# Four stages of an audio tower kernel: unrolled experts, an unrolled first MLP, 128-row products, and local attention as one stage

**Trace summary.** The page is one execution under the profiler, slowest core; times in us unless marked ns, Lnnn a source line. Parts: engine busy times, 40 slices in busy tenths (PEclk is TensorE's granted clock), DMA queues, the critical chain, the costliest instruction groups (busy, mean ns, idle before and its releaser), DMA issues. The chain is left out here.

```text
span 8079.3 us, 205168 instructions
## 1 busy us (share of the span) xinstructions
PE 6033.6 (75%) x88426; PEld 4094.9 (51%) x88426; DVE 4768.1 (59%) x10343; ACT 2857.9 (35%) x5107; POOL 84.6 (1%) x162
## 2 busy tenths in 40 slices
PE   4977777775678875137676778888888888888798
PEld 3346665664678874125322335444444444444476
DVE  4862323224988872731587866666666666666643
ACT  2433332331000002001465335454454554554444
POOL 0000000000000000000000000000000000000000
PEclk9985555555788985656677989999999999999899
DMA  0221121111110000100000000000000000000000
GB/s 28 94 77 43 34 49 34 39 30 57 46 39 24 16 13 1 54 14 0 1 1 5 8 1 2 2 2 2 2 2 2 2 2 2 2 2 2 10 1 9
DMA packets 136044, 152.43 MB, mean 19 GB/s; under 512 B 30902, under 2 KB 116078, under 8 KB 135022
## 3 DMA queue, kind: packets, MB, share of 16 engines
q1 hardware_dynamic: 133791, 137.45, 6.2%
q10 hardware_dynamic: 1359, 1.95, 0.1%
HBM read 77.06 MB, written 62.50 MB: 17 GB/s over the span
## 5 line engine op out<-in xcount | busy, mean ns | idle before, releaser
L2628 PE MATMUL ps<-pal_onehot,pal_gram 128*92 128x465 f32 (+1 forms) x1536 | 781.4, 591 | 81.7 <-DVE pal_onehot L3040 81.4
L2796 ACT ACTIVATE pal_rext<-ps 92x465 f32<-92x465 f32 (+1 forms) x768 | 424.6, 553 | 704.6 <-PE ps L2628 704.6
L3040 DVE TENSOR_SCALAR pal_onehot<-ps,pal_key_sb 92x465 f32<-92x465 f32 (+1 forms) x768 | 520.8, 690 | 233.1 <-PE ps L2620 232.5
L2648 PE MATMUL ps<-pal_rel,pal_w_sb 128*128 128x450 f32 (+1 forms) x768 | 442.5, 661 | 185.7 <-DVE pal_rel L2988 185.7
L2638 PEld LDWEIGHTS ps<-pal_onehot,pal_rext 128*51 128x51 f32 x15872 | 440.0, 136 | 218.1 <-issue 93.5
L2638 PE MATMUL ps<-pal_onehot,pal_rext 128*51 128x45 f32 x15872 | 480.5, 226 | 53.0 <-ACT pal_rext L2796 37.4
L856 DVE TENSOR_TENSOR fs_share<-ps,fs_mask 128x384 f32<-128x384 f32 x64 | 30.1, 534 | 703.5 <-PE ps L645 703.5
L1068 PE MATMUL ps<-fr_terms,ident 123*123 123x192 f32 x2304 | 433.6, 352 | 0.0
L1072 PE MATMUL ps<-fr_terms,ident 123*123 123x192 f32 (+1 forms) x1560 | 332.9, 373 | 126.4 <-DVE fr_terms L1188 126.1
L1068 PEld LDWEIGHTS ps<-fr_terms,ident 123*123 123x123 f32 x2304 | 427.1, 206 | 0.0
L2806 ACT ACTIVATE pal_act<-ps,pal_b1s 128x450 f32<-128x450 f32 (+1 forms) x384 | 249.0, 648 | 468.2 <-PE ps L2648 466.0
(11 more groups left out here) (493 smaller groups left out, 12121.2 us busy)
## 6 DMA issues: line engine op xcount, KB each, us to landing
fw_fields<-fw_made SPq DMA_DIRECT2D x64, 460.0 KB
fs_xq<-fw_fields SPq DMA_DIRECT2D x32, 368.0 KB, 5.3
fr_z<-fw_z SPq DMA_DIRECT2D x32, 184.5 KB
fr_state<-fw_r SPq DMA_DIRECT2D x16, 369.0 KB
fs_xr<-fw_fields SPq DMA_DIRECT2D x32, 184.0 KB, 5.1
fs_xv<-fw_fields SPq DMA_DIRECT2D x32, 184.0 KB, 3.7
fs_xw<-fw_fields SPq DMA_DIRECT2D x32, 184.0 KB, 3.0
fw_r<-fs_r SPq DMA_DIRECT2D x64, 92.0 KB
```

Source lines behind the costliest of these rows:

```text
L2628: nc.tensor.matmul(ps[0:T, GATHER_AT[j % 2]:GATHER_AT[j % 2] + (u1 - u0) * KM], gram[:, :], onehot[:, h, u0 * KM:u1 * KM], start=True, sto ...
L2648: nc.tensor.matmul(ps[:, HIDDEN_AT[s % 2]:HIDDEN_AT[s % 2] + wide], w1[:, :], rel[:, s % 2, 0:wide], start=True, stop=True).then_inc(hidde ...
L2796: nc.scalar.activation(rext[0:T, h, u0:u1, 0:KM], ps[0:T, GATHER_AT[j % 2]:GATHER_AT[j % 2] + (u1 - u0) * KM].rearrange("t (s k) -> t s k" ...
L3040: nc.vector.tensor_scalar(onehot[0:T, h, u0 * KM:u1 * KM], ps[0:T, SPREAD_AT[j % 2]:SPREAD_AT[j % 2] + (u1 - u0) * KM], key[:, 0:1], None, ...
```

**Starting point.**

| | before |
|---|---|
| median of 3 runs | 8082.32 us (8081.27 to 8090.06) |
| the profiled execution | 8081.05 us, span 8079.3 us |
| mean granted clock | 0.811 |
| given phase: first and last product start | 174.8 and 500.3 us |
| first MLP: first clear, first and last hidden product | 3051.4, 3068.8 and 3217.7 us |
| local attention: first clear, first head product, first clear of the projection, last addition | 3257.1, 3322.7, 3483.2 and 3557.2 us |
| top-1 experts: first clear, last addition | 3581.5 and 3912.8 us |

**Task.**

```python
# given phase: normalised tokens times one wide weight matrix, then features of it
qkv = jnp.einsum('sbd,ed->sbe', o, slow_W)

# first MLP, on the tokens with the highest ratings only
weights = (jnp.einsum('bsd,do->bso', x, wr) + br)[..., 0]
_, idx = jax.lax.top_k(weights, k)
h = jax.nn.gelu(jnp.einsum('bkd,dh->bkh', sel, w1) + b1)
y = (jnp.einsum('bkh,hd->bkd', h, w2) + b2) * w_sel[..., None]

# local attention: windows of 8 tokens, shifted by 4, 8 heads
qkv = win @ qkv_w + qkv_b
scores = jnp.einsum('whqd,whkd->whqk', q, k) * scale + bias
attn = jnp.einsum('whqk,whkd->whqd', jax.nn.softmax(scores, axis=-1), v)
out = attn @ proj_w + proj_b

# top-1 experts: one of 32 small MLPs for each token
idx = jnp.argmax(xf @ router_w.T + router_b, axis=-1)
h = jax.nn.relu(jnp.einsum('nd,ndh->nh', xf, jnp.take(W1, idx, axis=0)) + jnp.take(b1, idx, axis=0))
out = jax.nn.relu(jnp.einsum('nh,nhd->nd', h, jnp.take(W2, idx, axis=0)) + jnp.take(b2, idx, axis=0))
```

**Modification.** Four edits. In the given phase the turned tokens of each sequence get a place of 128 rows, the other half cleared to zero, and each product takes all 128 rows of the weights. The first MLP, local attention and the top-1 experts no longer use the staging copy and the hardware loop: they are unrolled, TensorE turns a group ahead of its use, and waits are on single groups. In the MLP the bias of the output is added on VectorE, the loop no longer waits for the ranking, and the addition to the stream is made in pieces. In local attention the three stages become one, in which the heads of a tile begin when its groups are stored, and the projection of a tile when its heads are stored. In the experts the choice for the next group is made one group ahead, and relu works by quarters of the hidden layer.

```diff
@@ the given phase
-        oT = ctx.enter_context(nc.sbuf_tensor("fw_oT", [128, 2, T], F32))
+        oT = ctx.enter_context(nc.sbuf_tensor("fw_oT", [128, 2, 2, T], F32))
...
+            nc.gpsimd.memset(oT[:, :, :, :], 0.0).then_inc(zeroed, 1)
...
-                        ins = nc.tensor.matmul(ps[0:T, at:at + b - a], oT[u * D:(u + 1) * D, i % 2, :], w[u * D:(u + 1) * D, a:b], start=True, stop=True)
+                        ins = nc.tensor.matmul(ps[0:T, at:at + b - a], oT[:, i % 2, u, :], w[:, a:b], start=True, stop=True)
...
-                nc.scalar.activation(oT[:, i % 2, :], ps[0:128, TURN:TURN + T], ACT.Copy).then_inc(oT_ready, 1)
+                for u in range(2):
+                    own = slice(u * D, (u + 1) * D)
+                    ins = nc.scalar.activation(oT[own, i % 2, u, :], ps[own, TURN:TURN + T], ACT.Copy)
+                ins.then_inc(oT_ready, 1)
@@ the first MLP, TensorE and VectorE
+            for n in range(NG):
+                if n + 1 < NG:
+                    turn_x(n + 1)
+                if n == 1:
+                    pe.wait_ge(rating_ready, 1)
+                    nc.tensor.transpose(ps[0:B, R_BANK:R_BANK + T], rated[:, :], m.ident[0:T, 0:T]).then_inc(rating_turned, 1)
+                if n == WHEN - 1:
+                    pe.wait_ge(kept_ready, 1)
+                    nc.tensor.transpose(ps[0:T, R_BANK:R_BANK + B], keptT[:, :], m.ident[0:B, 0:B]).then_inc(kept_turned, 1)
+                if n + 1 < NG:
+                    hidden(n + 1)
+                output(n)
...
+            for n in range(WHEN, NG):
+                take(n)
+                finish(n - WHEN)
+            for n in range(NG - WHEN, NG):
+                finish(n)
@@ local attention, SyncE and VectorE
+            for n in products[0]:
+                store(n)
             sp.wait_ge(padded, 16)
+            load_rows(0)
+            for n in products[1]:
+                store(n)
+            load_rows(1)
...
+            for i in range(3, tiles):
+                load_rows(i)
+                load_out(i - 2)
+            load_out(tiles - 2)
+            load_out(tiles - 1)
...
+            for i in range(tiles):
+                attend(i)
+                if i >= 3:
+                    add_results(i - 3)
+            for i in range(tiles - 3, tiles):
+                add_results(i)
@@ the top-1 experts, TensorE
+            turn_x(0)
+            rate(0)
+            turn_chosen(0)
+            for n in range(NG):
+                if n + 1 < NG:
+                    turn_x(n + 1)
+                pe.wait_ge(far_ready, n + 1)
+                hidden(n, 0)
+                hidden(n, 1)
+                if n + 1 < NG:
+                    rate(n + 1)
+                hidden(n, 2)
+                hidden(n, 3)
+                if n + 1 < NG:
+                    turn_chosen(n + 1)
+                output(n)
```

More of the change, by code:

```diff
@@ L1289, in depth_ffn @@
         steps = ctx.enter_context(nc.semaphore("mod_steps"))
-        t = Turned(nc, m, ctx, "mod")
         block = ctx.block()
         ps = m.ps
+        X_BANK, H_BANK, Y_BANK, R_BANK = 0, 512, 1536, 3584
+        NY = 4
+        RANKS = range(0, KEPT, 8)
+        WHEN = 9
         @block.gpsimd
         def _(pool):
[L1296 to L1299, removed]
+            nc.gpsimd.memset(xT[D:ROWS_PE, :, :], 0.0).then_inc(cleared, 1)
         @block.vector
@@ L1319, in _ @@
                 step(nc.vector.match_replace(left[:, :], top[:, :], left[:, :], GONE))
+                take(r + 1)
             nc.vector.scalar_tensor_tensor(keptT[:, :], left[:, :], GONE, ratingT[:, :], ALU.is_equal, ALU.mult).then_inc(kept_ready, 1)
+            for n in range(len(RANKS) + 1, WHEN):
+                take(n)
             dve.wait_ge(kept_turned, 1)
[L1323 to L1330, removed]
@@ new lines, in turn_x, with hidden @@
+            def turn_x(n):
+                if n >= 1:
+                    pe.wait_ge(x_ready, n)
+                for q in range(G):
+                    at = (n * G + q) * D
+                    ins = nc.tensor.transpose(ps[0:D, X_BANK + q * T:X_BANK + (q + 1) * T], m.xn[:, at:at + D], m.ident[0:T, 0:T])
+                ins.then_inc(x_turned, 1)
+            def hidden(n):
+                pe.wait_ge(x_ready, n + 1)
+                if n >= 1:
+                    pe.wait_ge(act_ready, n)
+                for k in range(2):
+                    ins = nc.tensor.matmul(ps[:, H_BANK + 512 * k:H_BANK + 512 * k + GT], w1[:, k * 128:(k + 1) * 128], xT[:, n % 2, :], start=True, stop=True)
+                ins.then_inc(hidden_ready, 1)
@@ new lines, in output @@
+            def output(n):
+                pe.wait_ge(act_ready, n + 1)
+                if n >= NY:
+                    pe.wait_ge(y_read, n - NY + 1)
+                for q in range(G):
+                    at = Y_BANK + n % NY * 512 + q * D
+                    for k in range(2):
+                        ins = nc.tensor.matmul(ps[0:T, at:at + D], g[:, n % 2, k, q * T:(q + 1) * T], w2[:, k * D:(k + 1) * D], start=(k == 0), stop=(k == 1))
+                ins.then_inc(y_ready, 1)
+            pe.wait_ge(weights, early.loaded)
@@ L1364, in _, with copy_x @@
         @block.scalar
         def _(act):
-            act.sem_inc(act_ready, 1)
-            act.wait_ge(weights, early.loaded)
[L1369 to L1379, removed]
+            def copy_x(n):
+                act.wait_ge(x_turned, n + 1)
+                if n >= 2:
+                    act.wait_ge(hidden_ready, n - 1)
+                nc.scalar.activation(xT[0:D, n % 2, :], ps[0:D, X_BANK:X_BANK + GT], ACT.Copy).then_inc(x_ready, 1)
@@ new lines, in gelu @@
+            def gelu(n):
+                act.wait_ge(hidden_ready, n + 1)
+                if n >= 2:
+                    act.wait_ge(y_ready, n - 1)
+                for k in range(2):
+                    ins = nc.scalar.activation(g[:, n % 2, k, :], ps[:, H_BANK + 512 * k:H_BANK + 512 * k + GT], ACT.Gelu_apprx_tanh, bias=b1[:, k:k + 1])
+                ins.then_inc(act_ready, 1)
+            act.wait_ge(weights, early.loaded)
+            act.wait_ge(cleared, 1)
+            copy_x(0)
+            for n in range(NG):
+                if n + 1 < NG:
+                    copy_x(n + 1)
+                gelu(n)
@@ L1414, in _, with store, load_rows @@
         @block.sync
         def _(sp):
+            def store(n):
+                sp.wait_ge(qkv_ready, n + 1)
+                for to, source in stored_parts(n):
+                    sp.dma_start(to, source).then_inc(qkv_stored[n], 16)
+            def load_rows(i):
+                for n in products[i]:
+                    sp.wait_ge(qkv_stored[n], 32)
+                if i >= 2:
+                    sp.wait_ge(out_ready, i - 1)
+                sp.dma_start(rows[:, i % 2, :], qkv_rows[i * 128:(i + 1) * 128, :]).then_inc(rows_loaded[i % 2], 16)
@@ new lines, in load_out @@
+            def load_out(i):
+                for k in range(i + 1):
+                    sp.wait_ge(out_stored[k], 16)
+                for n in results[i]:
+                    sp.wait_ge(x_turned, n + 1)
+                    own = slice(n * G, (n + 1) * G)
+                    sp.dma_start(x3[SHIFT:T, own], out_dram[own, 0:T - SHIFT, :].rearrange("b t d -> t b d")).then_inc(o_loaded[i], 16)
+                    sp.dma_start(x3[0:SHIFT, own], out_dram[own, TP - SHIFT:TP, :].rearrange("b t d -> t b d")).then_inc(o_loaded[i], 16)
@@ L1416, in _ @@
             sp.dma_start(w[:, :], c["winp_w"]).then_inc(weights, 16)
+            sp.dma_start(wo[:, :], c["wino_w"]).then_inc(weights, 16)
             sp.dma_start(qkv_dram[:, T - SHIFT:TP - SHIFT, :], c["win_w"][D:D + 1, :].unsqueeze(1).broadcast_to([B, TP - T, 3 * D])).then_inc(padded, 16)
[L1419 to L1426, removed]
@@ L1427, in _ @@
-            sp.wait_ge(stored[0], 16 * NG + 1)
-            sp.wait_ge(stored[1], 16 * NG + 1)
-            sp.wait_ge(padded, 16)
+            sp.dma_start(bias[:, :], c["win_bias"].broadcast_to([128, SC])).then_inc(bias_loaded, 16)
+            for n in products[0]:
+                store(n)
+            sp.wait_ge(padded, 16)
+            load_rows(0)
+            for n in products[1]:
+                store(n)
+            load_rows(1)
+            for i in range(2, 4):
+                for n in products[i]:
+                    store(n)
@@ L1431, in _ @@
+            load_rows(2)
+            load_out(0)
+            for i in range(4, tiles):
+                for n in products[i]:
+                    store(n)
+            for i in range(3, tiles):
[3 more added lines that the diff above has]
+            load_out(tiles - 1)
         @block.gpsimd
         def _(pool):
[L1433 to L1436, removed]
+            nc.gpsimd.memset(xT[D:ROWS_PE, :, :], 0.0).then_inc(cleared, 1)
@@ L1438, in _, with turn @@
+            pool.wait_ge(cleared, 1)
+            nc.gpsimd.memset(xT[D:D + 1, :, :], 1.0).then_inc(cleared, 1)
+            pool.wait_ge(cleared, 2)
```

(187 more changed lines are left out.)

387 lines of the change are left out of this document (127 added, 260 removed).

**Effect.** New time over old: 0.9608, so faster.

| | before | after |
|---|---|---|
| median of 3 runs | 8082.32 us | 7767.54 us (7766.03 to 7768.90) |
| the profiled execution, span | 8079.3 us | 7765.8 us |
| start of the first MLP | 3051.4 us | 3055.9 us |
| first MLP | 181.8 us | 99.7 us |
| local attention | 300.6 us | 209.6 us |

The ratio is 0.9608, with a 95% interval of 0.9586 to 0.9630: 3.9% faster. Each stage is taken from its first clear on GpSimd (in the first MLP from its first VectorE product) to its last addition, and its length is good to about 0.1 us. The layer norms between the stages last as long as before, 24 us each. The three stages are 82.1 + 91.0 + 160.6 = 333.7 us shorter; 4.5 us come back ahead of them and 15.6 us behind them, in code that the change doesn't touch.

What follows compares the result with a forecast made beforehand. VectorE was taken to set the pace in the given phase, the other three stages to be chains through several engines with little overlap. Gains of 3 + 150 + 50 + 87 = 290 us gave about 7790 us, between 7715 and 7875 us.

Steps and rivals of the forecast that it cites:

- The given phase: Given phase: VectorE sets the pace, the 128-row products lie off the path; 3 us less, from the first product.
- The slower end: Clock in the given phase falls to 0.5 and unrolled stages wait more than they overlap: 8110 us; chance of slower 0.02.
- The experts: Top-1 experts: a lead of one group removes waits and the clock rises; about 11 us a group, 150 us less.
- the waits at the old clock: Top-1 experts: without waits, at the old clock, 16 groups of about 15 us make 245 us, 86 less.
- The first MLP: First MLP: copy and gelu stay in the chain; 7 to 8 us a group, with the ranking's part 50 us less.
- bias products: First MLP: adding its bias on VectorE removes 32.9 us of matmuls.
- Local attention: Local attention, about 300 us: shorter parts ahead of and behind the heads, additions between the heads; 87 us less.
- The part ahead of the heads: Local attention: 65 us ahead of the heads shrink to the first three groups with store and load, about 27 us.
- The part behind them: Local attention: 74 us behind the heads shrink to one tile's share, about 22 us.

**Why the prediction was right, and where it was not.**

The forecast was 7790 us with a gain of 290; the kernel took 7767.5, a gain of 315. The main cause of the outcome is that in the top-1 experts and in the first MLP, TensorE no longer works at a lowered clock between short waits for other engines. In the experts, the largest part, it gains twice by that: the waits themselves go, and the granted clock rises, so that the same products take less time. Idle time of TensorE fell there by 86.5 us and its busy time by 74.1 us (clock 0.67 to 0.96). Of the 333.7 us by which the three stages got shorter, the runs that put such waits back account for 148.8 in the experts (two edits, 105.4 and 43.4) and 39.7 in the first MLP. That the waits hold the clock down was shown by running TensorE through them: with the lead of one group (the work on the next group begun before this one ends) taken out, the experts took 276.5 us at a clock of 0.79, and with products whose results nobody reads in the same waits 239.8 us at 0.98. Local attention, the third of the stages that got shorter, gained 91.0 us in another way, by three stages that became one.

The given phase, expected to bring 3 us from its first product: right that the 128-row products lie off the path, wrong in the 3 us. VectorE waited 10.3 us for the first product, 9.9 before, and with the 64-row products put back the kernel took 7768.0 us, the same within its runs. The slower end that the prediction named, 8110 us, should the clock fall to 0.5 in this phase and the unrolled stages wait more than they overlap, did not come: the clock fell there from 1.00 to 0.80, and the stages got denser.

The experts, expected at about 11 us a group and 150 us less: right in size and in both of its parts, waits and clock. The forecast had 86 us from the waits at the old clock and the rest from the clock; measured were 86.5 us of idle time and 74.1 of busy time, 160.6 us together. Which edit brought it, the forecast told only in part. It named the lead; that was worth 105.4 us. With the lead taken out and the relu again waiting for all four hidden products the stage took 319.9 us, so the relu by quarters of the hidden layer, which the forecast didn't price, was worth 43.4 us there, and the hardware loop with its staging copy only 11.8. The Trainium skill, "TensorE: Matmul & The Clock Gate", section "Part 1: The HAM clock gate (the "warmup" mystery)", has it that "the default state is throttled, and activity releases the throttle". The run with products in the waits agrees: 0.79 to 0.98 with nothing but activity added.

The first MLP, expected at 7 to 8 us a group and 50 us less: the term that was mis-sized, 82.1 us. The chain was read rightly: copy and gelu do stand between the products still, and TensorE still waits 1.56 us in each group. The step that failed was to price that chain at the old clock. With the lead taken out the clock was 0.50 throughout, the stage took 139.4 us and a group 7.82 us, as forecast; with the lead, the clock rose to full speed early in the stage, with two short falls after that, and a group took 4.63 us. The lead was worth 39.7 us, 38.6 of them in TensorE's busy time. Filling the waits without the lead gave 96.7 us for the stage instead of 139.4, as good as the lead's 99.7. What in the order lets the clock rise isn't settled: TensorE waits 1.56 us a group with the lead and 1.67 us without, once in the first case and twice in the second, and no run tests whether the longer work between waits is the reason.

That a group without the lead came out as forecast was luck in part. The forecast took 32.9 us of bias products off the chain, 2.1 us a group. Those are times of products that overlap with others; at the same clock of 0.50 their removal took 19.4 us off TensorE's busy time, 1.2 us a group. Most of the rest of the 1.96 us by which a group got shorter, 0.64, came from table loads of ScalarE (made before it goes from gelu to copy and back), which the forecast left out. The kernel before has 16 loads in the stage (20.6 us of busy time), of which one in every two groups, 1.28 us, stood ahead of a copy on which TensorE waits; the kernel after has one. The Trainium skill, "ScalarE activation tables: per-element evaluation and per-set limits", section "Table sets in the compiler and the runtime", says that the back end places the loads per block. The trace agrees: two loads in each pass of the loop of two groups, one in the unrolled stage. The ranking, now overlapped, no longer holds back the first hidden product, which starts 15.1 us sooner in the stage. These shares are read from traces; no run took them apart.

Local attention, expected to give 87 us: 91.0, by the two traces alone, as no run took it apart. The part ahead of the heads fell from 65.6 to 24.8 us, as expected (27). The part behind them came out near its 22 us, 23.8, but that was luck, as it came by another way than was forecast: not one tile's share, but eleven of the sixteen groups, nine of them 2.66 us apart, since TensorE waited 21.3 us for an addition that VectorE does only after the last heads.

The remaining 20.2 us between the three stages' 333.7 us and the measured 313.5 of the two profiles lie in untouched code, 16.7 of them in the palette attention (3043.1 us before, 3059.8 after). That is most likely scatter: in the eight profiles of this study its length runs from 3042.8 to 3059.8 us, the shortest in a kernel with all of the change but the lead in the experts, whose waits were filled. So the total came nearer to the forecast than its parts: the three stages gave 333.7 us where 287 were forecast, and these 20.2 us came back, by chance if it is scatter.

**What to carry to other kernels.**

Price a stage that waits in short steps at both clocks: what a removed wait is worth is its own length and, if the granted clock then rises, up to half of TensorE's busy time behind it (the same hidden products took 2.82 us at a clock of 0.50 and 1.47 at 1.00); here the second part was 74 of 161 us in the experts and nearly all of the lead's 40 in the first MLP. Where a chain can't be shortened, products whose results nobody reads, put into unused PSUM columns during the waits, show in one run what the clock costs, and can be the cure. Before a group of products is taken off a sum, look whether its time overlaps with that of its neighbours: 32.9 us of bias products were worth 19.4. When work is moved into one stage with in-order queues, look where each queue reaches the small step that frees a buffer: an addition placed behind the last large task held eleven of sixteen groups back.

**What the runs showed of the hardware that was not expected.**

With no wait longer than 1.12 us in its groups, TensorE stayed at its lower clock for a whole stage of 139.4 us (the first MLP without the lead), in which it was busy for 99 us; with the waits filled it ran at 0.92. The length of a wait alone doesn't decide it: with the lead it waited 1.56 us once a group, and the clock rose.

An f32 product over 128 rows, half of them zeros, was shorter than over 64. In the given phase the shortest TensorE instruction took 654 ns over 64 rows at a clock of 1.00, and 392 ns over 128 rows at a mean clock of 0.81; the columns are the same in both. Whether the row count by itself or the place of the 64 rows on the partitions makes the difference, no run separates.

With these products TensorE's clock in the given phase fell from 1.00 to 0.80, where it was busy for 107.8 of 166 us instead of 154.5; since VectorE sets the pace there, that cost nothing (7768.0 us with the 64 rows, 7767.5 with the 128).

In a hardware loop of two groups ScalarE loaded its tables twice in each pass, 1.28 us a load, and once in the whole unrolled stage; half of the loads delayed TensorE, the others were hidden.
